# Softplus from a sigmoid and a polynomial; the gate's projection moved behind the step sizes

### What is the reference?

```python
xz = x @ in_proj_w.T                       # 256 -> 2 * 512
xc, z = jnp.split(xz, 2, axis=-1)
xs = silu(causal_conv4(xc) + conv_b)
dbc = xs @ x_proj_w.T                      # 512 -> 48: dt 16, B 16, C 16
dt, Bm, Cm = dbc[..., :16], dbc[..., 16:32], dbc[..., 32:]
delta = softplus(dt @ dt_proj_w.T + dt_proj_b)      # *
dA  = exp(delta[..., None] * A)            # A = -exp(A_log), 512 x 16
dBx = (delta * xs)[..., None] * Bm[:, :, None, :]
# h = dA_t * h + dBx_t ; y_t = sum_n h * C_t   over 1354 steps
y = (ys + xs * D_skip) * silu(z)           # * (when z is computed)
out = y @ out_proj_w.T
```

### What does the change do?

The logarithm is now built from one sigmoid, s = sigmoid(-|v| - log 2), its square, and the square of an affine function of that square; VectorE multiplies s by (s*s + Q) and by ((A*s*s + B)^2 + C). ScalarE does two squares a block instead of four, and VectorE two products instead of four. TensorE does x_proj directly behind the input's first half, and the gate's half behind the step sizes and the first broadcast of B and C. ScalarE takes the gate's results behind the last squares, before it copies B for the first step.

```diff
     ("g2", 2 * T_ITEMS, 2 * NT),
-    ("mamba_in", T_ITEMS + 2 * DB * NC + NC, 0),
+    ("mamba_in", T_ITEMS + DB * NC + NC, 0),
     ("mamba_dt", NC * DB, 0),
+    ("mamba_z", NC * DB, 0),
...
-        sq = [work[:, (4 + i) * 1360:(4 + i) * 1360 + MN] for i in range(3)]
-        prod = work[:, 7 * 1360:7 * 1360 + MN]
+        sq1 = [work[:, (4 + i) * 1360:(4 + i) * 1360 + MN] for i in range(2)]
+        sq2 = [work[:, (6 + i) * 1360:(6 + i) * 1360 + MN] for i in range(2)]
...
@@ TensorE
-            for c in range(NC):
-                for d in range(DB):
-                    pe.wait_ge(h_used, i + 1)
-                    for k in range(KD):
-                        last = nc.tensor.matmul(psH[i % H_BANKS][:, 0:MW], mwin[:, k, DI + d * P:DI + (d + 1) * P],
-                                                xT3[:, k, c * MW:(c + 1) * MW], start=(k == 0), stop=(k == KD - 1))
-                    last.then_inc(h_done, 1)
-                    i += 1
-
             for k in range(DB):
                 pe.wait_ge(xs_ready, k + 1)
...
             spread(0)
+
+            for c in range(NC):
+                for d in range(DB):
+                    pe.wait_ge(h_used, i + 1)
+                    for k in range(KD):
+                        last = nc.tensor.matmul(psH[i % H_BANKS][:, 0:MW], mwin[:, k, DI + d * P:DI + (d + 1) * P],
+                                                xT3[:, k, c * MW:(c + 1) * MW], start=(k == 0), stop=(k == KD - 1))
+                    last.then_inc(h_done, 1)
+                    i += 1
             pe.wait_ge(h_used, H_BANKS + i)
             spread(1)
...
@@ ScalarE
-            i_z = i + DB * NC
+            i_z = H0["mamba_z"]
...
-            act.wait_ge(skip_added, 1)
-            gate_of(0)
             silu_of(DB - 2)
-            gate_of(1)
             silu_of(DB - 1)
-            gate_of(2)
-            i += NC * DB
...
-                own(nc.scalar.activation(delta[:, d, :], delta[:, d, :], ACT.Exp, scale=-1.0))
-                for j in range(len(QUADS)):
-                    m = len(QUADS) * d + j
-                    if m >= 3:
-                        act.wait_ge(m_poly, m - 2)
-                    nc.scalar.activation(sq[m % 3], delta[:, d, :], ACT.Square, scale=QUAD_SCALE, bias=quad_bias[:, j:j + 1])\
-                        .then_inc(sq_ready, 1)
+                own(nc.scalar.activation(delta[:, d, :], delta[:, d, :], ACT.Sigmoid, scale=-1.0, bias=log_bias[:, 0:1]))
+                if d >= 2:
+
+                    act.wait_ge(m_poly, 2 * (d - 1))
+                nc.scalar.activation(sq1[d % 2], delta[:, d, :], ACT.Square).then_inc(m_sq, 1)
+                act.wait_ge(m_sq, 2 * d + 1)
+                nc.scalar.activation(sq2[d % 2], sq1[d % 2], ACT.Square, scale=LOG_A, bias=log_bias[:, 1:2]).then_inc(m_sq, 1)
+
+            act.wait_ge(skip_added, 1)
+
+            act.wait_ge(h_used, H_BANKS + i_z)
+            for c in range(NC):
+                gate_of(c)
...
@@ VectorE
-                for j, (_, c_) in enumerate(QUADS):
-                    m = len(QUADS) * d + j
-                    dve.wait_ge(sq_ready, m + 1)
-                    stt(prod, sq[m % 3], c_, prod if j else delta[:, d, :], ALU.add, ALU.mult).then_inc(m_poly, 1)
-                    dve.wait_ge(m_poly, m + 1)
-                tt(delta[:, d, :], prod, u[:, d, :], ALU.add).then_inc(m_delta, 1)
+                dve.wait_ge(m_sq, 2 * d + 1)
+                stt(delta[:, d, :], sq1[d % 2], LOG_Q, delta[:, d, :], ALU.add, ALU.mult).then_inc(m_poly, 1)
+                dve.wait_ge(m_poly, 2 * d + 1)
+                dve.wait_ge(m_sq, 2 * d + 2)
+                stt(delta[:, d, :], sq2[d % 2], LOG_C, delta[:, d, :], ALU.add, ALU.mult).then_inc(m_poly, 1)
+                dve.wait_ge(m_poly, 2 * d + 2)
+                tt(delta[:, d, :], delta[:, d, :], u[:, d, :], ALU.add).then_inc(m_delta, 1)
```

More of the change, by code:

```diff
@@ L310, in build @@
         reset, _c = dsp[:, _c:_c + 8 * NT], _c + 8 * NT
-        quad_bias = dsp[:, _c:_c + len(QUADS)]
-        assert _c + len(QUADS) == DSP_W
+        log_bias = dsp[:, _c:_c + 2]
+        assert _c + 2 == DSP_W
         J16 = xT[:, 0:SLOTS * P // 2].bitcast(F16).rearrange("p (c j) -> p c j", c=SLOTS)
@@ L454, in build @@
         skip_added = sem("skip_added")
-        sq_ready = sem("sq_ready")
+        m_sq = sem("m_sq")
         m_poly = sem("m_poly")
@@ L2101, in _ @@
             combine("f3", 1)
-DSP_W = P + 2 * NU + 1 + SLOTS + 2 * NB + PER_E + 8 * NT + 4
+DSP_W = P + 2 * NU + 1 + SLOTS + 2 * NB + PER_E + 8 * NT + 2
 N_CONST = 13
-QUAD_SCALE = 0.5188665287671449
-QUADS = ((0.5237411279222889, 0.2974883426997083), (-1.2038626687903107, 0.11630015811709524),
-         (-0.7386612612698091, 0.726764027293887), (-0.04239635982498739, 0.876144758828375))
+LOG_A, LOG_B, LOG_C, LOG_Q = 0.5850303173065186, -0.1978394240140915, 1.0519403219223022, 1.8330445289611816
 def kernel(**inputs):
@@ L2144 @@
         np.array([[b[0] // 2 for b in UNIT] + [NU - 1 - b[-1] for b in UNIT]], f), P * np.arange(PER_E, dtype=f).reshape(1, PER_E), reset.reshape(1, 8 * NT),
-        np.array([[b for b, _ in QUADS]], f))], 1)
+        np.array([[-np.log(2.0), LOG_B]], f))], 1)
     g3sa = i["L3_gnn_W_sa"]
```

### What does the profiler show before the change?

The page is one execution under the profiler, slowest core; times in us unless marked ns, Lnnn a source line. Parts: engine busy times, 40 slices in busy tenths (PEclk is TensorE's granted clock), DMA queues, the critical chain, the costliest instruction groups (busy, mean ns, idle before and its releaser), DMA issues.

```text
span 1711.1 us, 21920 instructions
## 1 busy us (share of the span) xinstructions
PE 1352.6 (79%) x7950; PEld 977.6 (57%) x7950; DVE 1246.8 (73%) x1886; ACT 781.9 (46%) x1410; POOL 606.4 (35%) x388
## 2 busy tenths in 40 slices
PE   3792875698899999798928979798797999379993
PEld 3682654574788876585403333333566777368873
DVE  7655667856489975667499999999555556658885
ACT  2012664025468864322575656564342112258771
POOL 1002553000277750000027979888000000056762
PEclk8795897798999999898958989899899999589997
DMA  6013675011478870110000000000400000348883
GB/s 231 1 43 117 205 228 191 34 59 32 139 242 297 276 240 21 56 41 1 0 0 0 1 1 0 1 1 0 181 23 19 1 0 0 116 164 284 297 276 120
DMA packets 70728, 168.51 MB, mean 98 GB/s; under 512 B 16226, under 2 KB 37852, under 8 KB 70108
## 3 DMA queue, kind: packets, MB, share of 16 engines
q1 hardware_dynamic: 60716, 132.24, 23.1%
q0 software_dynamic: 9904, 34.87, 5.9%
HBM read 149.96 MB, written 17.12 MB: 98 GB/s over the span
## 4 chain that ended last, share of the span: by engine, by line
DVE 36%; PE 36%; DMA 10%; issue 8%; ACT 7%; SPq 2%; POOL 1%; DVEq 0%; ACTq 0%; POOLq 0%
PE psY L872 12%; DVE work L1956 10%; PE psY L836 4%; PE psH L821 4%; DVE wparts L1470 3%; PE psY L794 3%; DMA stage<-in_w 3%; PE psY L884 3%; PE psH L778 3%; DMA adjT<-in_w 2%; ACT xn L1163 2%; DVE work L1951 2%; DVE work L1604 2%; DVE work L1938 2%; DVE x L1647 2%
## 5 line engine op out<-in xcount | busy, mean ns | idle before, releaser
L794 PE MATMUL psY<-wparts,work 128*128 128x256 f16 x1740 | 205.9, 279 | 33.7 <-DVE wparts L1470 27.3
L778 PE MATMUL psH<-V,wparts 128*128 128x256 f16 (+1 forms) x2160 | 211.9, 258 | 23.5 <-DVE wparts L1470 14.9
L1956 DVE TENSOR_TENSOR_SCAN work<-psM,carry,work 128x452 f32<-128x452 f32 x192 | 207.0, 1137 | 10.1 <-ACT psM L1342 9.9
L685 POOL TENSOR_TENSOR work<-work,wparts 128x904 f32<-128x904 f32 x96 | 201.8, 2102 | 35.4 <-DVE work L1956 31.4
L778 PEld LDWEIGHTS psH<-V,wparts 128*128 128x128 f16 x2160 | 181.6, 100 | 48.5 <-DVE wparts L1470 17.1
L794 PEld LDWEIGHTS psY<-wparts,work 128*128 128x128 f16 x1740 | 171.7, 100 | 61.7 <-DVE wparts L1470 37.6
L1015 PE MATMUL psH<-work,ident 128*128 128x452 f32 x384 | 176.6, 587 | 35.7 <-POOL work L685 22.2
L1342 ACT ACTIVATE psM<-adjT,mA 128x452 f32<-128x452 f32 x192 | 123.1, 641 | 109.2 <-DVE work L1956 109.1
L601 POOL DMA_INDIRECT V<-xd_f,gi x32 | 40.7, 1271 | 343.8 <-DVEq L1589 333.3
L1015 PEld LDWEIGHTS psH<-work,ident 128*128 128x128 f32 x384 | 68.5, 197 | 141.4 <-issue 71.5
L1163 ACT ACTIVATE xn<-psH,b 128x256 f32<-128x256 f32 (+1 forms) x360 | 134.5, 463 | 2.8 <-PE psH L778 2.7
(11 more groups left out here) (300 smaller groups left out, 2372.1 us busy)
## 6 DMA issues: line engine op xcount, KB each, us to landing
stage<-in_w SPq DMA_DIRECT2D x72, 512.0 KB, 7.3
adjT<-in_w SPq DMA_DIRECT2D x54, 512.0 KB, 7.6
xT<-in_w SPq DMA_DIRECT2D x24, 512.0 KB, 7.3
work<-in_w SPq DMA_DIRECT2D x24, 512.0 KB, 7.3
wparts<-in_w SPq DMA_DIRECT2D x18, 512.0 KB, 7.3
adjT<-in_adj SPq DMA_DIRECT2D x11, 677.0 KB, 16.4
adjT<-in_adj POOLq DMA_DIRECT2D x1, 7447.0 KB, 21.5
tmp<-in_b SPq DMA_DIRECT2D x30, 128.0 KB, 4.7
```

What stands on the lines that cost most here:

```text
L685: nc.gpsimd.tensor_tensor(hC[k % 2][:, b, :], hS[k % 2][:, b, :], Cs[k % 4].rearrange("p (o n) -> p o n", o=1).broadcast_to([P, 2, MW]), A ...
L778: last = nc.tensor.matmul(psH[i % H_BANKS][:, f % 2 * w:(f % 2 + 1) * w], wp[fb][:, ws, 0, wq, (kk * fb + f) * P:(kk * fb + f + 1) * P], x ...
L794: last = nc.tensor.matmul(psY[y % Y_BANKS][:, 0:D], hB[fb][s][hq][:, f, h * P:(h + 1) * P], wp[fb][:, ws, 1, wq, f * D:(f + 1) * D], start ...
L1956: nc.vector.tensor_tensor_scan(hS[k % 2][:, d, :], psA[s % 2][:, 0:MW], dBx[k % 2][:, d, :], carry[:, n * DB + d:n * DB + d + 1], ALU.mult ...
```

### How fast was the old version?

| | us |
|---|---|
| median of 3 runs (lowest to highest) | 1707.71 (1702.6 to 1707.84) |
| the profiled execution | 1712.9 |
| its span in the profile | 1711.1 |
| busy: TensorE matmul / VectorE / ScalarE / GpSimd | 1352.6 / 1246.8 / 781.9 / 606.4 |
| granted TensorE clock, mean (share of full) | 0.893 |

### What happened to the run time?

The edit saved 0.54% of the run time.

| | before | after |
|---|---|---|
| median of 9 runs (lowest to highest), us | 1706.56 (1702.6 to 1707.84) | 1696.52 (1693.48 to 1701.41) |
| ratio, 95% interval | | 0.9946 (0.9932 to 0.996) |
| profiled execution / its span, us | 1712.9 / 1711.1 | 1698.2 / 1696.4 |
| mean granted clock | 0.893 | 0.897 |

The ratio is 9.2 us of 1706.56, with 6.8 to 11.6 us in the interval; the medians are 10.0 us apart.

The account below looks back on a forecast made before the run. The prediction took one chain without overlap, from the convolution to the first scan, as the bound. Gains of 13 + 1 + 1.5, less 1 for the clock, about 14.5 us, gave 1693 us, range 1687 to 1701.

Parts of the forecast that it names:

- the two gains: Before the scans: 13 us from x_proj's earlier result, and 12.8 us from two fewer VectorE products in each of four blocks.
- Step one: From convolution to x_proj's result: x_proj ahead of the gate's half wins 13 us, one or two less if TensorE's clock falls.
- Step two: From x_proj's result to the scans' first product: about 50.5 us instead of 51.7, so about 1 us, not 13.
- Step three: At the first scans: a TensorE warmed by the gate's matmuls should spare another 1 or 2 us.
- The sum: Over the whole change: 13 + 1 + 1.5, less 1 for the clock, about 14.5 us.
- The way to the other side: Gate's matmuls at half clock, 36 us instead of 20.7, and x_proj's last quarter too: about 1,710 us; slower 0.03.

Follow-up runs that it names:

- a second comparison: The whole change, unaltered, timed again on another chip against the kernel before (1710.78 us): 1699.28 us, ratio 0.9935.

### Why was the prediction right, and what its sum got wrong?

The forecast was 1693 us, in a range of 1687 to 1701, and "faster". The kernel took 1696.5 us against 1706.6, 0.9946 of it. The direction and the main mechanism held, that the gate's matmuls behind the step sizes hide most of one of the two gains. The gain was taken as about 14.5 us and came out as 9 to 10.

**The main cause.** The layer begins with one chain: input projection, convolution, x_proj, step sizes (the softplus), the first product of the scans, scans. The kernel is faster because two of four products of 1.6 us in each of four blocks left VectorE, which set the pace of the softplus. With this polynomial alone, in the old order, the stretch from x_proj's result to the first product of the scans fell from 51.7 to 38.8 us, the layer by 13.0 to 13.9 us and the time to 0.993 and 0.9911 of before in two comparisons. The reorder did not add to that: alone it gave 0.9983, 2.7 us in the layer, and beside the polynomial nothing that shows (the layer took 387.5 and 387.7 us with both, 386.7 and 387.6 with the polynomial alone). It brings x_proj's result 11.4 us sooner, and puts 20.6 us of the gate's matmuls on the path between the step sizes and the scans; in the whole change VectorE has the step sizes ready and then waits 12.39 us. With half of these matmuls left out the scans' first product came 9.1 us sooner, as much as the matmuls were shortened by, so it is they that end last there.

**Step one: x_proj's result comes 13 us sooner, one or two less for the clock.** Held: 11.4 us sooner (37.4 us after the layer's first matmul instead of 48.7). VectorE's four convolutions now set the time. TensorE waited 3.36 us for the last one and its silu, its granted clock was 0.62 over x_proj's last block, and that block took 3.86 us; with matmuls that nobody reads put into TensorE's waits it took 2.48.

**Step two: from x_proj's result to the first product the change gives about 1 us, not 13.** The mechanism was right, the size was off by 1.3 us: 51.8 us instead of the forecast 50.5, against 51.7 before, so this step gave nothing. The mis-sized term is the start of the gate's matmuls, taken as 26 us after x_proj's result without a sum behind it, and measured as 28.1. VectorE's first max of the third block frees a PSUM bank at 21.4 us; then the last step-size matmuls and the broadcasts of B and C, eight instructions, took 6.7 us at half clock. With TensorE kept busy ahead of them the same eight took 3.4. The 20.6 us of the gate's half were right, priced by the input's half, which also starts on a slow clock. What follows, from the gate's last matmul to the end of the first product, was taken as 3.8 us and took 3.1.

**Step three: a warmed TensorE spares the first scans 1 or 2 us.** The number held: from the first product to the end of the first third of the sequence 106.2 us in both profiles of the change, 107.6 before and 107.1 and 107.3 with the polynomial alone. Part of it is in the rows. The first broadcast behind the first product took 0.99 us instead of 1.84, and the second scan began 2.24 us after that product instead of 3.09. These are that broadcast's rows, before and after:

```profile
899.24 1.84 PE L995 MATMUL psY<-row,ident 48*128 48x452 f32 x2 [17.91 <-DVE work L1951]
...
889.56 0.99 PE L988 MATMUL psY<-row,ident 48*128 48x452 f32 x2 [3.16 <-DVE work L1955]
```

The reason given, a warmed TensorE, is not enough, though. With the extra matmuls in TensorE's waits the gate's half ran at full clock throughout (18.41 us), and yet the broadcast behind it took 1.70 us and the stretch 107.7. What decides it stays open, so a right number here does not make the reason right.

**The sum.** In the layer the change gave 13.1 us (400.6 to 387.5), 1.4 less than forecast, of which step two is 1.1 (nothing instead of 1) and step one 0.6 (11.4 instead of 13 less 1); step three is 0.1, and 0.4 us were won behind the first third, where no term stood. The timed runs show 9.2 us, between 6.8 and 11.6, and in a second comparison 11.1 (1 less 0.9935, of 1710.78), between 7.9 and 14.2. Where the other 2 to 4 us are is not shown. The layer of the whole change took the same within 0.3 us in two profiles, that of the polynomial alone within 0.9, but the kernel before has one profile only, of an execution of 1712.9 us where its nine timed runs took 1702.6 to 1707.8. The stages with unchanged code do vary: over the eight profiles the layer began between 795.4 and 800.3 us, and what follows it took 507.9 to 511.8 us, the longest in the one profile of the kernel before. No run here isolates it.

**The way to the other side** (the gate's matmuls and x_proj's last quarter at half clock, about 1710 us) came only in its small half: the granted clock was 0.90 over the gate's matmuls, and 0.62 over x_proj's last quarter, which cost 1.4 us.

**What the forecast did not say.** It wrote 13 us to the stretch that the reorder shortens and 1 to the stretch that the polynomial shortens, going down the chain in order of time. In the layer the sum holds within 1.4 us, but as an account of what each part is worth it misleads: measured singly, the polynomial gave 13.0 to 13.9 us and the reorder 2.7.

**VectorE and GpSimd.** In blocks two to four the first product takes 2.73 to 2.75 us instead of 1.57, before and after. Each time GpSimd multiplies delta by xs beside it. GpSimd's timeline in the kernel after, and VectorE's row of the same block before:

```profile
850.63 3.06 POOL L664 TENSOR_TENSOR wparts<-adjT 128x1356 f32<-128x1356 f32 x1 [84.52 <-DVE adjT L1944]
...
864.70 2.75 DVE L1938 SCALAR_TENSOR_TENSOR work<-work,adjT 128x1356 f32<-128x1356 f32 x1
```

GpSimd's product runs from 850.63 to 853.69, and VectorE's product given out at 852.37 ends at 855.12, 1.43 us after that. The Trainium skill ("SBUF — State Buffer", section "SBUF: two separate sides") says that VectorE and GpSimd share a pair of ports under an exclusive lock, which a VectorE instruction with two inputs in SBUF needs against a GpSimd one that reads SBUF, so that whoever comes second is blocked until the first is through; the trace agrees, with 1.2 us a block. So does the kernel with the extra matmuls: there the third block's product began 0.2 us before GpSimd's ended (858.06 against 858.27) and took 1.63 us, and the fourth's began after it and took 1.57. The change leaves the three waits as they were.

### What carries over to other kernels?

When two changes meet on one chain, time each alone, and work out for each what ends last with the other in place: here, in the layer, one was worth 13 us by itself, the other 2.7, and both together 13. Moving work out of a stretch where it delays the next stage is a gain only if it goes to where its engine is idle and nobody waits for what follows; before moving it, compare its end, slow clock included, with what would end last without it: here the gate's matmuls end 48.7 us after x_proj's result, the step sizes and their product with xs were ready at 37.8. Price matmuls that follow a quiet stretch by a row that also follows one.

### What did the runs show of the hardware?

TensorE's clock was low in the stretch with its waits, and what warming it gained here was given back: with extra matmuls in the waits the first product came 2.4 us sooner, and the layer took 387.3 us against 387.5. The granted clock of the kernel after by stretch (stretch, its length, busy time of each engine, then PEclk, DMA share and GB/s):

```profile
821.00:833.00 12.00, 7.49 (x19) 1.97 (x18) 10.56 (x7) 4.49 (x6) 0.00 (x0) 0.99 0.00 0
833.00:837.00 4.00, 3.75 (x6) 0.97 (x6) 0.00 (x0) 1.28 (x3) 0.00 (x0) 0.62 0.00 0
837.00:865.00 28.00, 20.11 (x29) 7.87 (x28) 21.04 (x18) 23.13 (x25) 6.13 (x2) 0.54 0.00 0
866.00:886.50 20.50, 20.40 (x48) 9.70 (x48) 9.36 (x8) 8.03 (x13) 3.07 (x1) 0.90 0.00 1
```

Of the two levels, 1.2 and 2.4 GHz, the stretch of the step sizes is nearly all at the lower, though TensorE counts as busy for 20.1 of its 28 us; the gate's half, without a pause, has 0.90. The Trainium skill ("TensorE: Matmul & The Clock Gate", section "Part 1: The HAM clock gate (the "warmup" mystery)") says that the throttled state is the default and that activity lifts it; the trace agrees, with 0.54 and then 0.90. Not expected was that the first broadcast behind the gate's matmuls, after 3.16 us of idle time in all three, ran at full clock with the whole change (0.99 us) but not with half of the gate's matmuls left out (1.84) or with the extra matmuls in TensorE's waits (1.70). Why is open.

ScalarE's table loads took 1.28 us each, and going from silu to sigmoid and back to silu took one each way. Between x_proj and the scans there are three where the kernel before had one, and neither of the two new ones held up the chain. The load ahead of the gate's copies (869.21) ran while TensorE went on with the gate's matmuls without a gap. The one for the decays, behind the copies, ran from 888.32 to 889.60, beside the first product; VectorE then waited 0.90 us for the first decay and 0.19 for the second, where before it waited 1.90 us for the second alone.
